# A six-layer perceiver block on one core: steps of its slots put in another order, weight splits and rotary projections moved

**Profile.** The page is one execution under the profiler, slowest core; times in us unless marked ns, Lnnn a source line. Parts: engine busy times, 40 slices in busy tenths (PEclk is TensorE's granted clock), DMA queues, the critical chain, the costliest instruction groups (busy, mean ns, idle before and its releaser), DMA issues.

```text
span 2966.3 us, 77437 instructions
## 1 busy us (share of the span) xinstructions
PE 2597.7 (88%) x31602; PEld 1815.5 (61%) x31602; DVE 1641.1 (55%) x2980; ACT 1513.6 (51%) x3754; POOL 1540.9 (52%) x1468
## 2 busy tenths in 40 slices
PE   4899989988788889998999999999999999866665
PEld 3676767766555556666776677667766676534432
DVE  3655555566678856664334433443333444668887
ACT  3666666666454433325555555555554554534345
POOL 4665555666455546554444444444444555455553
PEclk9999999999899989999999999999999999977877
DMA  6775556667456552334444444343444455433332
GB/s 190 154 157 126 129 118 127 134 154 137 114 110 125 117 120 65 93 83 92 101 101 104 93 86 115 77 106 83 115 86 115 88 110 117 95 79 84 63 64 72
DMA packets 628900, 318.76 MB, mean 107 GB/s; under 512 B 537412, under 2 KB 545476, under 8 KB 628552
## 3 DMA queue, kind: packets, MB, share of 16 engines
q1 hardware_dynamic: 628552, 313.82, 46.9%
HBM read 158.54 MB, written 25.17 MB: 62 GB/s over the span
## 4 chain that ended last, share of the span: by engine, by line
PE 60%; DVE 20%; ACT 7%; issue 6%; DMA 3%; POOL 2%; SPq 1%; ACTq 0%; DVEq 0%
PE bank L1538 54%; PE bank L1635 4%; DVE arena L1390 2%; DVE arena L1385 2%; DVE arena L1395 2%; DMA xg<-xn_scratch 2%; DVE arena L399 2%; DVE arena L1298 2%; ACT arena L1108 1%; ACT arena L1097 1%; DVE arena L1368 1%; ACT arena L383 1%; DVE arena L1378 1%; DVE arena L1309 1%; PE bank L1630 1%
## 5 line engine op out<-in xcount | busy, mean ns | idle before, releaser
L1538 PE MATMUL bank<-arena 128*128 128x512 bf16 (+5 forms) x9216 | 1265.9, 294 | 54.6 <-DVE arena L399 33.3
L1538 PEld LDWEIGHTS bank<-arena 128*128 128x128 bf16 (+2 forms) x9216 | 737.1, 100 | 501.9 <-issue 66.5
L1538 PE MATMUL bank<-xg,arena 128*128 128x256 bf16 (+1 forms) x7200 | 892.1, 283 | 97.6 <-DMA xg<-xn_scratch 50.3
L1538 PEld LDWEIGHTS bank<-xg,arena 128*128 128x128 bf16 (+1 forms) x7200 | 721.6, 103 | 228.0 <-issue 62.2
L983 POOL TENSOR_TENSOR arena<-arena 128x384 f32<-128x384 f32 (+1 forms) x256 | 309.0, 1207 | 516.2 <-DVE arena L1313 515.9
L978 POOL TENSOR_TENSOR arena<-arena 128x512 bf16<-128x512 f32 x256 | 301.9, 1181 | 370.4 <-ACT arena L1082 368.4
L1100 ACT ACTIVATE arena<-bank 128x512 bf16<-128x512 f32 (+2 forms) x320 | 173.8, 544 | 398.8 <-PE bank L1538 397.9
L1108 ACT ACTIVATE arena<-bank,arena 128x192 f32<-128x192 f32 x768 | 313.8, 420 | 98.9 <-DVE arena L1309 95.9
L1305 DVE TENSOR_TENSOR arena<-bank,arena 128x512 bf16<-128x512 f32 (+1 forms) x192 | 127.9, 666 | 273.9 <-ACT arena L1100 273.9
L1121 ACT ACTIVATE arena<-bank 128x192 bf16<-128x192 f32 (+1 forms) x256 | 119.2, 466 | 232.5 <-PE bank L1635 216.3
L1323 DVE TENSOR_TENSOR X<-bank,X 128x512 f32<-128x512 f32 x128 | 88.1, 689 | 267.2 <-PE bank L1538 266.2
(11 more groups left out here) (136 smaller groups left out, 2879.4 us busy)
## 6 DMA issues: line engine op xcount, KB each, us to landing
arena<-in_ctxT SPq DMA_DIRECT2D x256, 256.0 KB, 3.7
xg<-xn_scratch SPq DMA_DIRECT2D x176, 256.0 KB, 3.7
xn_scratch<-arena SPq DMA_DIRECT2D x80, 256.0 KB, 3.2
wstage<-in_L_xattn_Wq SPq DMA_DIRECT2D x8, 1024.0 KB
wstage<-in_L_xattn_Wo SPq DMA_DIRECT2D x8, 1024.0 KB
arena<-arena SPq DMA_TRANSPOSE x320, 3.7
X<-in_x SPq DMA_DIRECT2D x4, 1024.0 KB, 10.5
out_x<-X SPq DMA_DIRECT2D x16, 256.0 KB, 2.0
```

Source lines behind the costliest of these rows:

```text
L1538: mm = pe.matmul(ps, stat(s), mov(m), start=first and n == 0, stop=last and n == 2, skip_group_check=True)
```

**Starting point.**

| | us |
|---|---|
| median of 3 runs (lowest, highest) | 2962.51 (2961.4, 2962.9) |
| the profiled execution's own time | 2968.21 |
| its span | 2966.3 |
| PE busy | 2597.7 (88%) |
| VectorE (DVE) busy | 1641.1 (55%) |
| ScalarE (ACT) busy | 1513.6 (51%) |
| GpSimd (POOL) busy | 1540.9 (52%) |

**Task.**

```python
x = x + _L0_xattn_ref(_layernorm(x), ctx_4096, ...)  # 16 heads of 96, 4 key/value heads, keys = 512 context + 64 latent rows
x = x + _L0_attn_ref(_layernorm(x), ...)             # 32 heads of 16, causal, biases
x = x + _L0_ffn_ref(_layernorm(x), ...)              # relu^2 MLP and a routed latent expert
x = x + _L1_xattn_ref(_layernorm(x), ctx_4096, ...)  # 32 heads of 128, 4 key/value heads
x = x + _L1_attn_ref(_layernorm(x), ...)             # 32 heads of 16, 8 key/value heads, rotary, causal
x = x + _L1_ffn_ref(_layernorm(x), ...)              # ternary weights, quantized rows, gelu

# in _L1_attn_ref
q = q * cos + _rotate_half(q) * sin
k = k * cos + _rotate_half(k) * sin
att = jnp.einsum('bhgqd,bhkd->bhgqk', qg, k) / math.sqrt(D_HEAD)
probs = jax.nn.softmax(jnp.where(causal, att, -jnp.inf))
```

**Modification.** Three things are changed, and no instruction's shape. (1) In both cross-attentions the weight splits (`w`) stand at the front of their slots and not at the end; the second's output projections come one slot later, as the first's did, with the split of its output weights. (2) In the second self-attention a rotary projection's high part on ScalarE becomes part of the step `low`, and the fills are laid out so that the fills of one projection stand in one slot and its `low` in the front of the next; the read of normalized rows goes from slot 0 to slot 2 of a group, for three groups ahead. (3) In both self-attentions the steps of an output tile are split by name (`pve` ScalarE's high part and `rest` VectorE's low part; `out` PE's product and `add` VectorE's addition); `out` and `add` come behind `scores`, and in the first `sum` comes ahead of the second fill and `pv`. Lead-in slots are laid out to match.

```diff
--- before.py
+++ after.py
@@ -47,6 +47,7 @@
         self.scale = float(hd) ** -0.5
         self.packed = hd == 96
         self.lag = 1 if self.packed else 0
+        self.out_lag = 1
         self.outs = 3 if self.packed else self.nh
         self.fills = [("q", n) for n in range(self.nh // 2)] + [("kc", 0), ("kl", 0), ("vc", 0), ("vl", 0)]
         self.nf = len(self.fills)
@@ -476,16 +477,16 @@
                 put("exp", u + 3)
             elif u == 0:
                 put("pv", -c.lag)
-            if u == c.lag:
+            if u == c.out_lag:
                 put("out", 1, -1)
-            if u == 2 + c.lag:
+            if u == 2 + c.out_lag:
                 put("out", 0)
             put("norm", u + 3)
             if not last:
                 order += [("load", n, NG) for n in c.loads.get((g, u), ())]
-                order += [("w", n, NG) for n in c.splits.get((g, u), ())]
-            if (g, u) == (0, 1 + c.lag):
-                order += [("w", n, 0) for n in c.out_w]
+                order = [("w", n, NG) for n in c.splits.get((g, u), ())] + order
+            if (g, u) == (0, 1 + c.out_lag):
+                order = [("w", n, 0) for n in c.out_w] + order
             return order
 
         def cross_head(c, h, last, first=False):
@@ -494,7 +495,7 @@
             for g in range(NG):
                 for at, u in ((g, 1), (g, 2), (g, 3), (g + 1, 0)):
                     slots.append([(c, what, n, h * NG + G, G % 2, h + G // NG, G % NG) for what, n, G in cross_slot(c, at, u, last, first)])
-            if last and c.lag:
+            if last:
                 G = h * NG + NG - 1
                 slots.append([(c, "out", 1, G, G % 2, h, NG - 1)])
             return slots
@@ -513,7 +514,7 @@
 
             order = []
             if c.rope:
-                fills = {0: [(4, 1), (5, 1)], 1: [(6, 1), (7, 1)], 2: [(0, 2), (1, 2)], 3: [(2, 2), (3, 2)]}
+                fills = {0: [(6, 1), (7, 1)], 1: [(0, 2), (1, 2)], 2: [(2, 2), (3, 2)], 3: [(4, 2), (5, 2)]}
             else:
                 fills = {0: [(2, 1), (3, 1)], 1: [(4, 1)], 2: [(5, 1), (0, 2)], 3: [(1, 2)]}
 
@@ -522,20 +523,48 @@
                     ahead, n = divmod(n, UNITS)
                 if U + ahead < NG:
                     order.append((c, what, n, U + ahead, (U + ahead) % 2, 0, 0))
-            if u == 0:
-                put("xg", 0, 2)
-            put("fill", *fills[u][0])
             t = U * GT + (u + 1) // 2 - (2 if u % 2 else 1)
-            if t >= 0:
-                order.append((c, "out" if u % 2 else "pve", t % GT, t // GT, t // GT % 2, 0, 0))
-            put("top", u + 2)
-            put("scores", u + 3)
-            for n, ahead in fills[u][1:]:
-                put("fill", n, ahead)
-            put("pv", u)
-            put("sum", u + 3)
-            if c.rope and u != 1:
-                put("low", {2: 0, 3: 1, 0: 2}[u], 1 if u == 0 else 2)
+
+            def done(what):
+                order.append((c, what, t % GT, t // GT, t // GT % 2, 0, 0))
+            if c.rope:
+                if u == 2:
+                    put("xg", 0, 3)
+                if u % 2 == 0 and t >= 0:
+                    done("pve")
+                if u % 2 == 0 and t >= 0:
+                    done("rest")
+                if u != 1:
+                    put("low", *{2: (0, 2), 3: (1, 2), 0: (2, 1)}[u])
+                put("fill", *fills[u][0])
+                put("top", u + 2)
+                put("scores", u + 3)
+                if u % 2 and t >= 0:
+                    done("out")
+                if u % 2 and t >= 0:
+                    done("add")
+                for n, ahead in fills[u][1:]:
+                    put("fill", n, ahead)
+                put("pv", u)
+                put("sum", u + 3)
+            else:
+                if u == 0:
+                    put("xg", 0, 2)
+                put("fill", *fills[u][0])
+                if u % 2 == 0 and t >= 0:
+                    done("pve")
+                if u % 2 == 0 and t >= 0:
+                    done("rest")
+                put("top", u + 2)
+                put("scores", u + 3)
+                if u % 2 and t >= 0:
+                    done("out")
+                if u % 2 and t >= 0:
+                    done("add")
+                put("sum", u + 3)
+                for n, ahead in fills[u][1:]:
+                    put("fill", n, ahead)
+                put("pv", u)
             return order
 
         ROWS = (("r1", 0), ("r2", 1), ("ra", 2), ("rp", 2), ("r3", 3), ("r4", 4))
@@ -573,31 +602,32 @@
             d = put(("scores", 2, 0), ("exp", 2, 0), ("top", 1, 0), ("norm", 2, 0))
             return [a, b, d + [(c, what, n, G, G % 2, 0, G) for what, n, G in cross_slot(c, 0, 0, False, True)]]
 
-        def self_rest(c, left):
+        def self_rest(c):
 
             def put(*what):
                 return [(c, w, n, U, U % 2, 0, 0) for w, n, U in what]
 
-            def fill(n, U):
-                return [("fill", n, U)] + ([("low", n // 2, U)] if c.fills[n][0] == "r" else [])
-            f = [fill(n, U) for n, U in left]
-            half = (len(f) + 1) // 2
-            return [put(("scores", 0, 0), *f[0], ("sum", 0, 0), *sum(f[1:half], [])),
-                    put(("scores", 1, 0), ("top", 0, 0), *f[half], ("sum", 1, 0), *sum(f[half + 1:], [])),
-                    put(("scores", 2, 0), ("top", 1, 0), ("sum", 2, 0))]
+            def unit(n, *fills):
+                first, rest = fills[:1], fills[1:]
+                return put(("scores", n, 0), *[("top", n - 1, 0)] * (n > 0), *first, ("sum", n, 0), *rest)
+            if c.rope:
+                return [put(("fill", 0, 1)) + unit(0, ("fill", 1, 1)),
+                        put(("low", 0, 1), ("xg", 0, 2), ("fill", 2, 1)) + unit(1, ("fill", 3, 1)),
+                        put(("low", 1, 1), ("fill", 4, 1)) + unit(2, ("fill", 5, 1))]
+            return [unit(0, ("fill", 4, 0), ("fill", 5, 0)), unit(1, ("fill", 0, 1), ("fill", 1, 1)), unit(2)]
 
         def self_stage(slots, c):
 
             where, s = len(slots), STAGES.index(c) + 1
             slots += [self_slot(c, U, u) for U in range(NG) for u in range(UNITS)]
-            slots += [[(c, what, GT - 1, NG - 1, (NG - 1) % 2, 0, 0)] for what in ("pve", "out")]
+            slots += [each(c, what, NG - 1, [GT - 1]) + each(c, then, NG - 1, [GT - 1]) for what, then in (("pve", "rest"), ("out", "add"))]
             return [(where + min(2 * t + 3, 2 * NT + (1 if c.rope else 0)), t, s) for t in range(NT)]
 
         def cross_last(slots, c):
 
             where, s = len(slots), STAGES.index(c) + 1
             slots += cross_head(c, KV - 1, True)
-            return [(where + 4 * g + (1 if n == 0 else 3) + c.lag, g * GT + n, s) for g in range(NG) for n in range(GT)]
+            return [(where + 4 * g + (1 if n == 0 else 3) + c.out_lag, g * GT + n, s) for g in range(NG) for n in range(GT)]
 
         def lay_rows(slots, finals):
 
@@ -641,7 +671,7 @@
                 weights_in(slots, A0, 2, [4, 8, 12, 16, 19, 20, 21, 22])
                 lead(slots, end, A0, [(-8, ("xg", 0, 0)), (-6, ("zero", 0, 0), ("fill", 0, 0)), (-5, ("fill", 1, 0)), (-4, ("xg", 0, 1)),
                                       (-3, ("fill", 2, 0)), (-1, ("fill", 3, 0))])
-                slots += self_rest(A0, [(4, 0), (5, 0), (0, 1), (1, 1)])
+                slots += self_rest(A0)
                 at = len(slots)
                 finals += self_stage(slots, A0)
             if layers > 2:
@@ -650,14 +680,14 @@
                 lead(slots, end, F0, [(-7, ("xg", 0, 0)), (-5, ("fill", 0, 0)), (-4, ("fill", 1, 0)), (-3, ("xg", 0, 1), ("fill", 2, 0)),
                                       (-2, ("fill", 3, 0)), (-1, ("fill", 4, 0)), (0, ("fill", 5, 0), ("fill", 6, 0), ("norms", 0, 0))])
                 at = len(slots) - 2
-                (out,), (pve,) = slots.pop(), slots.pop()
+                outs, ends = slots.pop(), slots.pop()
                 for t in range(NT):
                     U, n = t // GT, t % GT
                     fills = each(F0, "fill", U + 1, (range(0, 4), range(4, 7))[n]) if U + 1 < NG else []
                     if U + 1 == NG and layers > 3:
                         fills = each(X1, "fill", 0, range(4 * n, 4 * n + 4))
                     slot = ffn_slot(fills, t)
-                    slots.append([pve] + slot[0:2] + [out] + slot[2:] if t == 0 else slot)
+                    slots.append(ends + slot[0:2] + outs + slot[2:] if t == 0 else slot)
                 if layers == 3:
                     slots.append(ffn_slot([], NT))
             if layers > 3:
@@ -686,10 +716,10 @@
             if layers > 4:
                 end = len(slots) - 1
                 weights_in(slots, A1, end - 17, [end - 9, end - 8, end - 6, end - 5])
-                lead(slots, end, A1, [(-9, ("xg", 0, 0)), (-6, ("zero", 0, 0)), (-5, ("fill", 0, 0)), (-4, ("xg", 0, 1), ("fill", 1, 0), ("low", 0, 0)),
```

(36 more changed lines are left out.)

**Predicted.** TensorE (PE) was taken to set the pace nearly everywhere, with gains only from its waits on other engines' in-order programs. Terms of 31, 25 and 11 us sum to 67 us, less 7 us, giving 2903 us, range 2865 to 2950.

**After the run.** The edit saved 1.8% of the run time.

The changed kernel takes 2910.1 us (median of 4 runs, 2907.09 to 2911.34) against 2962.7 us: ratio 0.9822, 95% interval 0.9805 to 0.9839, so 52.6 us less. The forecast was 2903 us in a range of 2865 to 2950.

The account below looks back on a forecast made before the run.

Parts of the forecast that it names:

- The splits are worth 31 us.: Both cross-attentions: splits in front of a slot remove most of PE's 46.4 us waits, a third may come back: 31 us.
- 7 us off for the extra slot and new waits.: End of the second cross-attention: 7 us taken off the 67 us sum for an extra slot of lag and new waits.
- The second self-attention gives 25 us, a quarter of PE's waits there.: Second self-attention: rotated-copy chain a slot later and residual step first let VectorE run fuller; 25 of about 106 us.
- The first self-attention gives 11 us.: First self-attention: output product behind scores and earlier row sum shorten the score chain; a quarter of 46 us, 11 us.
- It would be slower if VectorE met the exponentials unready.: Slower case, 0.11: VectorE stalls at exponentials or splits, some 0.6 us in each of 64 self-attention slots, giving 3000 us.

**Why the prediction was right.**

The main cause of the 52.6 us is that PE no longer waits for weight splits in the second cross-attention. Before, PE stood for 33.4 us there, six times, because ScalarE and VectorE, which work in order, did a split at the end of a slot, and the product that reads it is in the next. With nothing changed but the splits put in front, the kernel took 2915.95 us against 2960.3 us, 44 us less (ratio 0.9852), and that stretch of the kernel went from 1331.1 to 1296.1 us. The new orders of the two self-attentions took some 14 us each, and the second cross-attention's later output projections cost 20 us or more: 44 + 14 + 14 - 20 is 52 us.

- **"The splits are worth 31 us."** Right mechanism, too small: 44 us. PE's wait of 46.4 us was discounted by a third for evacuations behind the splits. That did come back: in the second cross-attention 15.4 us (projections waited 14.7 us for their evacuation and not 5.5, the value product 7.0 and not 0.8), so that PE's idle time fell by some 24 us, from 61.2 to 36.9. But the stretch became 35.0 us shorter. The other 11 us are PE's busy time, 1269.9 us before and 1259.2 us after for the same matmuls: the term that was left out is the clock. At one head's transition 24 products took 5.28 us behind a wait of 6.48 us and 2.78 us elsewhere, and 7.90 us behind a wait of 5.02 us and 5.34 us elsewhere; the groups around them were granted 0.93 and 0.92 of full speed and 1.00 without these waits. In the first cross-attention the wait of 12.9 us for splits went and the value product's wait for its evacuation rose from 8.1 to 21.6 us; the scatter of the traces hides what was gained. That the place of a split counts there too is shown by one run: with the outputs late, the split of the output weights moved back to its slot's end cost 16 us (2959.97 against 2943.85 us), all of it ahead of the second cross-attention.
- **"7 us off for the extra slot and new waits."** The failed term. The second cross-attention's outputs a slot later cost 28 us beside the splits alone (2943.85 against 2915.95 us), and 20 us in the full change (with them put back it takes 2890.56 us, ratio 0.9756 against 0.9822). Outputs stood in two slots of every four, together with one query projection or with the key projections; one slot later they stand with three of the four query projections or with the value projections, and the other slots are left short. A plain group of four slots stays at 37.0 us, for PE still has no gap. But where splits hold ScalarE and VectorE, PE waits: the two groups at a head's transition took 77.8 us with the outputs early and 82.4 us with them late, and the stage's end 8 us more, from its last context split to the next first scores. That the short slots are the reason fits this, but is argued; what is shown is that it isn't the place of the output weights' split, since moving that to its slot's end took the wait at the value product from 19.7 to 5.8 us and raised the projections' wait from 15.8 to 27.5 us, with the stretch as long (1317.2 against 1320.0 us).
- **"The second self-attention gives 25 us, a quarter of PE's waits there."** Alone it gives 14 us (ratio 0.9953). The mechanism holds: the stage went from 324.5 to 302.7 us, VectorE's busy time stays at 245 us and its idle time falls by 21 us, in part the wait for the rotated copy (18.2 to 10.4 us). PE's wait at the value product for VectorE's residual step (the low part of the attention output) fell from 46.8 to 13.7 us, while that for VectorE's rotary products rose from 3.7 to 16.7 us. So the stage gave a fifth of PE's 106 us, and the stretch ahead of its first scores became 4.3 us longer, for one more projection stands there: 17.5 us net in the trace, inside the interval of the measured gain (9 to 18 us).
- **"The first self-attention gives 11 us."** Alone it gives 14 us (ratio 0.9952). The gain is at the value product, whose wait fell from 24.1 to 16.9 us, and in the clock, 0.96 instead of 0.93. The scores' wait hardly fell, from 24.0 to 21.5 us: the shifted scores came earlier, and then the low part of the keys came last.
- **"It would be slower if VectorE met the exponentials unready."** It does wait for them in the first self-attention, but 25.9 us in all against 19.1, and ScalarE's wait for GpSimd's normalization fell by 22.8 us, and the stage became shorter.

So that the total came within 7 us is partly luck. The splits were worth 13 us more than was said and the first self-attention 3 us more; the second gave 11 us less, and the later outputs cost about 20 us, where 7 us had been taken off for them and new waits together.

**What to carry to other kernels.**

Where engines play one list of steps in order, a long preparatory step (here a weight split of 1.9 us on ScalarE and 2.3 us on VectorE, four per head) belongs in front of the slot ahead of its first reader, if its input has long been there: look for waits of the bottleneck engine that are few and long, and price them at their length plus the lower clock behind them (here 2.5 us behind a wait of 5 to 6.5 us), less the waits that take their place. Shifts of whole steps are not free even where the steady state shows none of it: measure each part of a bundled change alone, for here one part took back 20 us of what the others won. Reordering a stage that is limited by a chain over four engines did not give back all of the bottleneck's waits there: 14 of 46 us in one stage, 22 of 106 us in the other, for as one wait falls another engine's comes last.

**What the runs showed of the hardware.**

A wait of PE cost more than its length. In the second cross-attention, groups of 310 or 311 matmuls took PE 37.2 us of busy time at a granted clock of 1.00, and 39.7 us at 0.92 to 0.93, where PE had stood still for 6.48 and 5.02 us; the 24 products right behind these waits took 2.5 us longer than the same number of the same shape elsewhere. The clock is at one of two levels, 1.2 or 2.4 GHz, so 0.93 is a stretch of which a part ran at the lower one. Behind a wait of 2.89 us, in the kernel with the splits in front, 24 products took 2.79 us, as long as without a wait.

The same code up to the same point ended its first 720 us at times that differed by almost 10 us from trace to trace (721.1, 726.5 and 730.7 us), so one trace cannot show a gain of a few us there.
